# Linear layer and second attention's preparation fused by batch, bias as bf16 rows, queries from latents, zero products in waits

## The diff under test

`lora_linear` and `second_prepare` become one block in which each batch passes from statistics to linear layer, statistics again, latents and values. The bias enters PSUM by a product of three rows of ones with three bf16 rows that sum to the fp32 bias; these rows are cut by GpSimd in the weight stage, and sent through DRAM. The split gets a unit per half batch that makes query latents, held twice (partitions 0 to 63 and 64 to 127); the two products of a query rope unit read the two copies. ScalarE now casts all third parts. `keep_warm` issues products of a zero tile, whose result nothing reads. In the last stage the order is changed and GpSimd's bias is gone.

```diff
+        def keep_warm(pe, at, n):
+            for _ in range(n):
+                nc.tensor.matmul(bank(at), ident_bf[:], idle[:], start=True, stop=True)
...
# split: TensorE
-                                wait_part2(pe, n - WHOLES)
+                                if latent(n - WHOLES):
+                                    pe.wait_ge(latents_copied, halves(n - WHOLES + 1))
+                                else:
+                                    pe.wait_ge(part2_done, cuts(n - WHOLES + 1))
+                            if job["of_latents"]:
+                                pe.wait_ge(latents_copied, halves(n))
                             if rope(n):
-                                nc.tensor.matmul(partner(n), job["w_partner"], job["x"](b, half), start=True, stop=True)
+                                nc.tensor.matmul(partner(n), job["w_partner"], job["x_partner"](b, half), start=True,
+                                                 stop=True)
                             nc.tensor.matmul(whole(n), job["w"], job["x"](b, half), start=True,
                                              stop=True).then_inc(projected, 1)
# split: VectorE
-                        m = n - SECOND_LAG - 1
-                        if m >= 0 and not rope(m):
-                            dve.wait_ge(part1_off, m + 1)
-                            nc.vector.tensor_copy(part(m, 2), whole(m)).then_inc(part2_content, 1)
# split: ScalarE
+                        if n < NU and latent(n):
+                            nc.scalar.copy(latents[:, halves(n) % 2, :], whole(n)).then_inc(latents_copied, 1)
...
-                        if 0 <= m and rope(m):
-                            act.wait_ge(part1_off, m + 1)
-                            nc.scalar.copy(part(m, 2), whole(m)).then_inc(part2_rope, 1)
+                        if 0 <= m and not latent(m):
+                            act.wait_ge(part1_off, cuts(m + 1))
+                            nc.scalar.copy(part(m, 2), whole(m)).then_inc(part2_done, 1)
# last stage
                         def make(b):
                             pe.wait_ge(copied, b + 1)
                             wait(pe, added, b)
+                            for h in range(2):
+                                nc.tensor.matmul(bank(MADE + h), ones_3[:], lora_b_parts[:], start=True, stop=False)
                             for k in range(TB):
...
-                        for b in range(2):
+                        keep_warm(pe, TURN, 28)
+                        for b in range(B):
                             out.spread(pe, b)
                             out.project(pe, b)
-                        for b in range(B):
-                            turn(b)
-                            if b + 2 < B:
-                                out.spread(pe, b + 2)
-                                out.project(pe, b + 2)
-                            make(b)
+                            if b >= 2:
+                                turn(b - 2)
+                            if b >= 3:
+                                make(b - 3)
+                        turn(2)
+                        make(1)
+                        turn(3)
+                        make(2)
+                        make(3)
...
+                        for b in range(B):
+                            if b + 2 < B:
+                                out.invert(dve, b + 2)
                             out.add(dve, b)
                             mid.moments(dve, b)
+                            if b + 1 < B:
+                                out.normalize(dve, b + 1)
+                            if b >= 3:
+                                add(b - 3)
                             mid.offset(dve, b)
+                        for b in range(1, B):
+                            add(b)
...
-                            nc.gpsimd.tensor_tensor(xs[:, rows, :], xs[:, rows, :], lora_half_b[:].unsqueeze(1).to_broadcast(
-                                [P, TB, D]), ALU.add).then_inc(bias_added, 1)
# lora_and_second_prepare: TensorE
+                        keep_warm(pe, IDLE, 26)
+                        turn_x(0)
+                        keep_warm(pe, IDLE, 4)
+                        turn_x(1)
+                        make(0)
+                        turn_x(2)
+                        make(1)
+                        turn_x(3)
+                        make(2)
+                        make(3)
+                        keep_warm(pe, IDLE, 4)
+                        pe.wait_ge(weights_in, 16 * len(loads))
+                        turn_y(0)
+                        turn_y(1)
+                        latent(0)
+                        latent(1)
+                        keep_warm(pe, IDLE, 4)
+                        turn_kv(0)
+                        turn_y(2)
+                        latent(2)
+                        values(0)
+                        turn_kv(1)
+                        keep_warm(pe, IDLE, 4)
+                        turn_y(3)
+                        latent(3)
+                        values(1)
+                        turn_kv(2)
+                        values(2)
+                        keep_warm(pe, IDLE, 2)
+                        turn_kv(3)
+                        keep_warm(pe, IDLE, 2)
+                        values(3)
# its VectorE: add(b) is followed at once by that batch's second statistics
+                        def add(b):
+                            dve.wait_ge(made, b + 1)
+                            x8 = xs[:, rows_of(b), :].rearrange("p t d -> p (t d)")
+                            nc.vector.scalar_tensor_tensor(x8, banks(MADE, MADE + 2), 0.5, x8,
+                                                           ALU.mult, ALU.add).then_inc(added, 1)
+                            dve.wait_ge(added, b + 1)
+                            after.moments(dve, b)
# its units for the split
+                def query_rope(g):
+                    return dict(kind="rope", of_latents=True, w=w_qrope[0:QR, g, :], w_partner=w_qrope[QR:P, g, :],
+                                bias=(None, None), tables=(cos, sin), x=latent_rows(0), x_partner=latent_rows(QR),
+                                dram=parts_dram["second", "q"], rows=[(0, P, g, 32)])
+                query_latent = dict(kind="latent", of_latents=False, w=w_q2[:], x=batch_half(xn_t))
+                cut_units(ph, [key_rope(0), query_latent] + [key_rope(g) for g in range(1, NG)] +
+                          [content("k", w_kdec, batch_half(kv_t))] + [query_rope(g) for g in range(NG)] +
+                          [content("q", w_qdec, latent_rows(0))], local, latents)
```

More of the change, by code:

```diff
@@ L694, in cut_units, with latent, cuts, halves @@
             part1_off = sem(ph + "part1_off")
-            part2_rope = sem(ph + "part2_rope")
-            part2_content = sem(ph + "part2_content")
+            part2_done = sem(ph + "part2_done")
             parts_out = [sem(ph + f"parts_out{s}") for s in range(DEPTH)]
             def rope(n):
-                return units[n][1]["w_partner"] is not None
+                return units[n][1]["kind"] == "rope"
+            def latent(n):
+                return units[n][1]["kind"] == "latent"
+            cut = [n for n in range(NU) if not latent(n)]
             def ropes(n):
                 return sum(rope(x) for x in range(n))
-            def sent(n):
[L708 to L714, removed]
+            def cuts(n):
+                return sum(x < n for x in cut)
+            def halves(n):
+                return sum(latent(x) for x in range(n))
+            def slot(n):
+                return cuts(n) % DEPTH
+            def sent(n):
+                return sum(len(units[x][1]["rows"]) for x in cut[slot(n):cuts(n):DEPTH])
             def whole(n):
@@ L730, in _ @@
                         m = n - FIRST_LAG
-                        if 0 <= m < NU:
-                            pe.wait_ge(part0_done, m + 1)
+                        if 0 <= m < NU and not latent(m):
+                            pe.wait_ge(part0_done, cuts(m + 1))
                             nc.tensor.matmul(whole(m), minus_ident[:], part(m, 0), start=False, stop=True,
@@ new lines, in _ @@
+                    for n in range(NU):
+                        if not rope(n):
+                            continue
+                        b, job, half = units[n]
+                        turn = ropes(n)
+                        cos, sin = (x[:, half * BANK:(half + 1) * BANK] for x in job["tables"])
+                        bias, partner_bias = job["bias"]
+                        dve.wait_ge(projected, n + 1)
+                        wait(dve, whole_added, turn - TURNS + 1)
+                        if bias is None:
+                            nc.vector.tensor_tensor(rot[:, turn % TURNS, :], partner(n), sin,
+                                                    ALU.mult).then_inc(partner_done, 1)
+                            nc.vector.tensor_tensor(whole(n), whole(n), cos, ALU.mult).then_inc(whole_scaled, 1)
+                        else:
```

(153 more changed lines are left out.)

373 lines of the change are left out of this document (140 added, 233 removed).

## The program it belongs to

```python
x = x + 0.5 * fp4_ffn(layernorm(x)); x = x + attention_1(layernorm(x)); x = x + 0.5 * fp4_ffn(layernorm(x))
x = x + 0.5 * L1_ffn(layernorm(x))     # the linear layer: h @ (W + up_aux @ lora_up @ lora_down @ down_aux).T + b
x = x + L1_attn(layernorm(x))          # the second attention
x = x + 0.5 * L1_ffn(layernorm(x))     # the same linear layer again, in the last stage
# L1_attn, x is (4, 1024, 128), 16 heads, causal:
kv_c = x @ W_kv                        # rank 32
kv_c = kv_c * rsqrt(mean(kv_c * kv_c) + EPS) * g_kv
q_c = x @ W_q                          # rank 64
k_content = heads(kv_c @ W_kdec, 8); v = heads(kv_c @ W_vdec, 8); q_content = heads(q_c @ W_qdec, 8)
k_rope = rope(heads(x @ W_krope, 32)); q_rope = rope(heads(q_c @ W_qrope, 32))
out = softmax(causal(concat(q_content, q_rope) @ concat(k_content, k_rope).T * scale)) @ v
return out @ W_o
```

## The kernel as it stood

| what | us |
|---|---|
| median of 3 runs (lowest to highest) | 2293.21 (2292.27 to 2296.92) |
| the profiled execution, and its span | 2290.82, 2289.0 |
| last add of the quantized layer starts; first product of the split starts | 1256.55; 1365.75 |
| the split: first product; last cast of a third part | 1365.75; 1548.33 |
| first casts of three rope units in a row | 1404.18, 1406.33, 1408.47 |
| the same cast five units (four rope, one content) apart | 1404.18 and 1415.32 |
| the split's three VectorE operations on one rope unit, starts | 1406.35, 1406.96, 1407.68 |
| last stage: first load issued; first product; last add | 2216.26; 2222.40; 2283.55 |
| busy share of the span: PE, DVE, ACT, POOL | 82%, 70%, 58%, 8% |

### Profiler output for the unedited kernel

The page is one execution under the profiler, slowest core; times in us unless marked ns, Lnnn a source line. Parts: engine busy times, 40 slices in busy tenths (PEclk is TensorE's granted clock), DMA queues, the critical chain, the costliest instruction groups (busy, mean ns, idle before and its releaser), DMA issues. The chain is left out here.

```text
span 2289.0 us, 32505 instructions
## 1 busy us (share of the span) xinstructions
PE 1873.5 (82%) x10986; PEld 838.7 (37%) x10997; DVE 1598.5 (70%) x2688; ACT 1335.3 (58%) x2745; POOL 192.3 (8%) x393
## 2 busy tenths in 40 slices
PE   0663769999999999969566379994799999999975
PEld 0453412222222222236355363331244444444434
DVE  5895669999999999644697427774366666666625
ACT  1542627888888888835453336661355656565642
POOL 2002300000000000012000300001000000000002
PEclk9876769999999999979787559996799999999987
DMA  1000140101010010020000105555434333333221
GB/s 50 1 1 28 42 98 17 34 20 34 20 30 24 19 33 20 8 56 1 1 0 1 35 0 166 172 173 151 117 83 121 98 120 104 115 113 109 74 50 37
DMA packets 81486, 135.90 MB, mean 59 GB/s; under 512 B 16696, under 2 KB 66254, under 8 KB 73632
## 3 DMA queue, kind: packets, MB, share of 16 engines
q1 hardware_dynamic: 77772, 132.56, 20.3%
q10 hardware_dynamic: 3552, 1.32, 0.3%
HBM read 88.44 MB, written 45.38 MB: 58 GB/s over the span
## 5 line engine op out<-in xcount | busy, mean ns | idle before, releaser
L1405 ACT ACTIVATE p_probs<-banks 128x512 f32<-128x512 f32 (+3 forms) x1792 | 875.2, 554 | 332.4 <-PE banks L1306 321.9
L1306 PE MATMUL banks<-p_q,p_k 51*128 51x512 bf16 (+8 forms) x2560 | 709.0, 353 | 19.7 <-issue 7.1
L1362 DVE TENSOR_REDUCE p_rowmax<-banks 128x1 f32<-128x1024 f32 x512 | 603.5, 1220 | 51.6 <-PE banks L1282 36.7
L1282 PE MATMUL banks<-p_k,p_q 48*128 48x512 bf16 (+4 forms) x1792 | 529.4, 371 | 55.6 <-DMA p_k<-second_k_parts 23.0
L1366 DVE CUSTOM_DVE_ANT_0 p_masked_scores<-banks,p_unmasked 128x896 f32<-128x896 f32 (+7 forms) x512 | 380.7, 757 | 249.4 <-issue 191.7
L1324 PE MATMUL banks<-p_probs,p_v 128*32 128x512 f32 (+3 forms) x3584 | 433.1, 560 | 6.2 <-ACT p_outs L1375 5.4
L1306 PEld LDWEIGHTS banks<-p_q,p_k 51*128 51x128 bf16 (+2 forms) x2560 | 232.6, 97 | 507.1 <-ACT p_probs L1405 330.7
L1282 PEld LDWEIGHTS banks<-p_k,p_q 48*128 48x128 bf16 (+1 forms) x1792 | 130.1, 97 | 203.6 <-DVE p_rowmax L1362 67.7
L1324 PEld LDWEIGHTS banks<-p_probs,p_v 128*32 128x32 f32 x3584 | 73.9, 108 | 135.7 <-issue 84.8
L1311 PE MATMUL banks<-mask_kq,ident_bf 128*128 128x128 bf16 x512 | 111.3, 221 | 0.0
L638 PE MATMUL banks<-ident,p_h_u 128*128 128x128 f32 (+1 forms) x192 | 45.2, 425 | 80.0 <-DVE p_h_u L585 80.0
(11 more groups left out here) (209 smaller groups left out, 2030.2 us busy)
## 6 DMA issues: line engine op xcount, KB each, us to landing
p_q<-second_q_parts SPq DMA_DIRECT2D x96, 320.0 KB
p_k<-second_k_parts SPq DMA_DIRECT2D x96, 320.0 KB
second_k_parts<-p_parts SPq DMA_DIRECT2D x32, 384.0 KB, 3.0
second_q_parts<-p_parts SPq DMA_DIRECT2D x32, 384.0 KB, 3.3
attention_out<-p_outs SPq DMA_DIRECT2D x256, 18.0 KB
p_k<-first_k_parts SPq DMA_DIRECT2D x64, 64.0 KB
p_rows<-attention_out SPq DMA_DIRECT2D x32, 128.0 KB, 5.0
first_k_parts<-p_parts SPq DMA_DIRECT2D x32, 96.0 KB, 1.9
```

Source lines behind the costliest of these rows:

```text
L1282: last = nc.tensor.matmul(big[:, find_bank(i, n) + half, 0:w], operand(qe, s, 0, j, r, q0, q0 + P), operand(ke, s, 0, j, r, c0, c0 + w), s ...
L1306: last = nc.tensor.matmul(big[:, score_bank(slot), c0 - half * BANK:BANK], operand(ke, s, c, j, r, kt * P, (kt + 1) * P), operand(qe, s, c ...
L1362: nc.vector.tensor_reduce(rowmax[:, x, at:at + 1], src[:, 0:w], AX.X, ALU.max, negate=True).then_inc(found, FOUND)
L1405: nc.scalar.activation(probs[:, n % PROBS, heads[u % HG], c0:BANK], big[:, score_bank(slot), c0:BANK], ACT.Exp, scale=scale).then_inc(exp_ ...
```

## Expected

Preparation was taken as bound by latency, the split by TensorE, and the last stage's savings as mostly on the chain. Gains of 42, 20 and 13 us gave 2293 - 42 - 20 - 13 = 2218 us, range 2198 to 2240.

## On the chip

Run time went down by 2.4%.

The changed kernel takes 2238.99 us, median of 4 runs (2238.35 to 2241.56), beside 2292.9 for the kernel before (2292.27 to 2296.92); the ratio is 0.9763, with a 95% interval of 0.9746 to 0.978. That is 53.9 us less, where 75 had been forecast. The profiled execution took 2238.35 us, its span is 2236.3 us.

What follows compares the result with a forecast made beforehand.

Steps and rivals of the forecast that it cites:

- 42 us forecast: Preparation, from quantized layer to split: batch order shortens a latency-bound 109 us pass to 67, a gain of 42.
- the clock taken for the products of this chain: Preparation: old durations in the new order give 63 us at TensorE's full clock, 75 to 80 at half; 67 taken.
- the 63 of the chain at full clock: Preparation: existing durations chained through the new batch order, with TensorE at full clock, give about 63 us.
- 20 us forecast: Split: 20 us gained in all from ScalarE's cast, latent products and query overlap, with 2 for a warm start.
- The reading: Split: TensorE is the limit and waits for VectorE's third part; ScalarE's cast removes 16 times 1.27, 20 us.
- The latent products: Split: 8 latent products of 0.86 cost 7 us, taken off the cast's 20, leaving 13 gained.
- the overlap of the two query products: Split: if fp32 query products on separate partitions overlap by half, 32 units each lose 0.4, 13 us more.
- a start at full clock: Split: a warm start counted as 2 us within the 20 taken in all.
- 13 us forecast: Last stage: 14 us gained, less 1 for 28 zero products that may hold the first real one.
- the 14 taken: Last stage: slow offsets (2.29 us, three times) and a 3.75 us product group (1.95 at full clock) go, mostly on the chain.

## Looking back

### Why the prediction was right on the way and too large in size

**The main cause.** The kernel became 53.9 us faster by three gains: 24.0 us where the linear layer, statistics, latents and values now go through one block by batch (109.2 to 85.2 us between the quantized layer and the split), 20.6 us in the split (189.6 to 169.1), and 8.8 us in the last stage (67.3 to 58.5). The second attention, which doesn't change, is 2.2 us shorter in the profiled execution, and the part ahead of the fused stage 2.8 us longer. All three gains had been named beforehand; the sum was 75 us mainly because the first was counted as if TensorE ran at nearly its full clock: a mean granted clock of 0.93 in place of 0.71 is worth 12.9 us.

**The fused stage: 42 us forecast, 24.0 measured.** The forecast chained the old durations in the new order: about 63 us with TensorE at full clock, 75 to 80 at half clock, and 67 was taken. This is the step that failed: the clock taken for the products of this chain. TensorE ran at a mean granted clock of 0.71, and in the second half mostly at 0.50, where 16 value products take 3.78 us. The 46 zero products were trusted to prevent that, and were worth nothing: with all zero products left out the stage takes 85.20 us, with them 85.22. They held the clock for the first 20 us (1.00 up to 1282 us) and brought the first latent products 2.8 us forward; then came waits of TensorE that had none (0.50 behind the one that ends at 1283.23 us), and six further on stood ahead of real products at a granted clock of 0.50 to 0.54 and cost 2.45 us. With 92 zero products, in those waits too, the granted clock was 0.93 and the stage took 72.3 us (the kernel 2223.99 us). So 12.9 of the 18.2 us by which 67 fell short are the clock. Even then the stage is 9 us longer than the 63 of the chain at full clock, so the chain itself was also counted short.

The other 5 us are probably in part the fixed order of VectorE, read from the trace and not tried. The fourth batch's offset, ready to be made once GpSimd's power ended at 1272.76, stands behind the first batch's add and statistics, so that ScalarE's fourth normalization starts only at 1279.99:

```profile
1271.12 1.64 POOL L245 TENSOR_TENSOR rstd<-var_eps,minus_half 128x8 f32<-128x8 f32 x1 [0.87 <-DVE var_eps L239]
...
1276.09 1.22 DVE L2044 SCALAR_TENSOR_TENSOR xs<-banks,xs 128x1024 f32<-128x1024 f32 x1 [4.99 <-PE banks L1965]
...
1279.79 0.16 DVE L250 SCALAR_TENSOR_TENSOR shift<-moments,rstd 128x8 f32<-128x8 f32 x1
...
1279.99 3.19 ACT L1883 ACTIVATE p_xn<-xs,shift,rstd 128x128 f32<-128x128 f32 x8 [2.71 <-DVE shift L250]
```

VectorE was idle for 4.99 us ahead of that add; the short offset would have fitted there.

Not all of the 24.0 us is the order by batch. In the kernel before, the second statistics' offset was ready at 1305.02 us, but ScalarE's normalization stood behind the copies of the products of W_q with the query weights, which the change does without:

```profile
1304.83 0.19 DVE L277 SCALAR_TENSOR_TENSOR shift<-moments,rstd 128x32 f32<-128x32 f32 x1 [1.75 <-POOL rstd L295]
1305.60 3.75 PE L1937 MATMUL banks<-p_w_qrope,p_w_q_t 64*128 64x512 f32 x4 [14.49 <-PEq L254]
1309.81 1.01 ACT L1904 COPY p_q_rope<-banks 128x1024 f32<-128x1024 f32 x1 [21.30 <-PE banks L1939]
```

The normalization started at 1311.31 us, so up to 6 us of the gain are these products. No run separates them from the new order.

**The split: 20 us forecast, 20.6 measured.** The reading was that TensorE sets the time and loses 1.27 us in every five units to VectorE's cast of a content unit's third part, 20 us in all. With only that cast moved to ScalarE in the kernel before, the split fell by 17.2 us, so this one line is most of the gain. The latent products were to cost 7 us and the overlap of the two query products to return 13, a net gain of 6; the step from that kernel to the full change is 3.4. The overlap is complete and not half as assumed (starts at 1421.63 and 1421.64, a unit in 1.60 us of TensorE instead of 2.15, so 0.55 saved where 0.4 was counted), but VectorE then needs 1.93 us a unit, and between 1380 and 1500 us TensorE's weight loads wait 34.1 us for ScalarE's first casts, which wait for VectorE in turn. That this keeps the rest is read from the trace and was not tried. With both products on the same 64 rows the split took 191.0 us, so the latents pay only with the overlap. The 26 us of these terms had been cut to 18 by a guess and 2 us added for a start at full clock, which didn't come (the first 4 us ran at a granted clock of 0.50; it did come, at 2.6 us, once the clock was held to the end of the stage before). All three terms were too large, so that 20 and 20.6 agree is luck.

**The last stage: 13 us forecast, 8.8 measured.** The offsets that took 2.29 us beside GpSimd's bias add take 0.17, as expected. Three of them save 6.4 us, and the product group of 3.75 us that now takes 2.05 saves 1.7; these two terms make 8.1 us, near the 8.8 measured, and the 14 taken (less 1 for the zero products) held some 6 us for which the forecast named nothing. Nor did the projections reach full clock: the first, once 28 zero products had run right up to the first real product, still took 3.63 us, and the next 3.78 and 3.44 (3.79, 3.79 and 3.56 before), at granted clocks of 0.53, 0.50 and 0.55 (0.50, 0.50 and 0.53 before); TensorE waits for VectorE ahead of each (1.31, 3.09 and 2.53 us). No run separates the offsets from the new order of this stage. Without any zero product the stage takes 59.2 us, so those 28 are worth 0.7 us in these single profiles, within what the stage varies by.

**Not in the forecast: 2.3 us lost at the start.** The bias is cut into bf16 rows by GpSimd while VectorE quantizes the weights. VectorE in the kernel after, with GpSimd's operation beside it:

```profile
19.39 1.14 POOL L390 TENSOR_TENSOR lora_b_rest<-lora_b,lora_b_row 1x512 f32<-1x512 f32 x1
19.50 1.10 DVE L320 TENSOR_SCALAR w_inv<-w_inv 128x70 f32<-128x70 f32 x1
20.62 1.76 DVE L321 TENSOR_TENSOR w_u<-w,w_inv 128x1120 f32<-128x1120 f32 x1
...
22.42 1.58 DVE L322 TENSOR_SCALAR w_e<-w_u 128x1120 uint32<-128x1120 uint32 x1
24.03 1.03 DVE L323 TENSOR_SCALAR w_e<-w_e 128x1120 f32<-128x1120 f32 x1
```

These four took 0.20, 1.32, 0.74 and 0.75 us in the kernel before, 2.46 us less; the first statistics start at 36.10 us instead of 33.82. They are as long in the run without zero products (1.11, 1.75, 1.57, 1.03) and short again where only the cast was moved in the kernel before (0.20, 1.33, 0.74, 0.74). The same price had been read off for the last stage, and not looked for where the bias work went. The operation of 0.20 us lasted 1.10 here, to 20.60 us, with GpSimd's beside it up to 20.53.

### What to carry to other kernels

When work becomes shorter than its waits, ask what TensorE's clock will be in each of them before counting a product at full speed; filler products that cover only the early waits may bring nothing (46 of them did here, while 92 up to the end of the chain brought 12.9 us), and one that runs behind a wait's end can delay real work (six of them cost 2.45 us). In a rotation of banks, look for the one operation on another engine that frees a bank late in its program order: moving one cast brought 17.2 us. Work that is taken from one stage to spare VectorE its GpSimd neighbour must not land beside VectorE in another: without GpSimd's bias add the offset took 0.17 us in place of 2.29, and four operations of the weight stage took 2.46 us more beside the cutting of the bias.

### What the runs showed of the hardware that was not expected

- Products of a tile of zeros held the granted clock: about 11 us into the stage it was 1.00 with them (1270 to 1274 us) and 0.50 without (1276 to 1280 us).
- Two fp32 products on the same 64 rows and two bf16 products on 128 rows cost 2.45 us a unit; on 128 rows each they cost 2.15, and on separate 64 rows 1.60.
- More instructions took less busy time: 382 TensorE instructions in 61.7 us at a clock of 0.93, 337 in 66.8 us at 0.71.
